# A transformer layer for 16 sequences: the first pair's step written out on its own, a second pair of banks for its maxima, and four value transfers a pair

**Profile.** One profiled execution on the slowest core, in us unless ns is written; L12 is line 12 of the kernel. 1 busy time (PEld: TensorE's weight loads), 2 busy tenths in 40 slices (PEclk: granted clock), 3 DMA queues, 4 the chain that ended last, 5 costly groups with the idle time before them and its releaser, 6 DMA issues.

```text
span 500.4 us, 16474 instructions
## 1 busy us (share of the span) xinstructions
PE 403.1 (81%) x7007; PEld 279.0 (56%) x7007; DVE 301.3 (60%) x832; ACT 262.2 (52%) x361; POOL 202.3 (40%) x237
## 2 busy tenths in 40 slices
PE   1447575899979897899889997989789986988696
PEld 1223343475746665576646564666557663756476
DVE  4465455665757666765866585756685575456323
ACT  2205123647575657557573747565755654373351
POOL 6515373443564084516453355507451636100000
PEclk9858675799999999999999999999999998799889
DMA  7532420233014211421033302430141200000000
GB/s 229 148 86 66 114 67 9 63 95 87 3 55 127 68 25 56 118 52 49 5 106 83 83 4 55 127 76 15 36 126 39 54 3 24 2 3 3 21 3 21
DMA packets 32849, 30.10 MB, mean 60 GB/s; under 512 B 4341, under 2 KB 28424, under 8 KB 32648
## 3 DMA queue, kind: packets, MB, share of 16 engines
q1 hardware_dynamic: 32776, 29.05, 21.8%
HBM read 4.52 MB, written 2.10 MB: 13 GB/s over the span
## 4 chain that ended last, share of the span: by engine, by line
PE 40%; DVE 28%; ACT 14%; issue 8%; DMA 5%; SPq 3%; POOL 1%; ACTq 0%; DVEq 0%; POOLq 0%
PE down L1087 10%; DVE neg_max L692 9%; PE up L1075 8%; ACT probs L547 5%; DMA q_stack<-maxT 3%; DVE acc L805 3%; DVE rsum L736 3%; PE score L992 3%; PE max L951 3%; PE att L1009 3%; PE max L959 2%; ACT xn L505 2%; PE att L1026 2%; PE score L985 2%; ACT L547 2%
## 5 line engine op out<-in xcount | busy, mean ns | idle before, releaser
L470 POOL TENSOR_TENSOR p_sum<-p_sum,probs 128x256 f32<-128x256 f32 (+2 forms) x120 | 107.9, 899 | 57.7 <-ACT probs L547 43.8
L692 DVE TENSOR_REDUCE neg_max<-max 128x4 f32<-128x1024 f32 (+3 forms) x93 | 97.3, 1046 | 56.0 <-PE max L959 55.9
L547 ACT ACTIVATE probs<-score 128x1024 f32<-128x1024 f32 (+1 forms) x80 | 75.0, 937 | 79.1 <-PE score L992 78.9
L1087 PE MATMUL down<-w_sb,hidden 128*128 128x128 f32 x720 | 92.6, 282 | 6.2 <-DVE acc L805 6.2
L1087 PEld LDWEIGHTS down<-w_sb,hidden 128*128 128x128 f32 x720 | 85.2, 194 | 13.0 <-issue 8.5
L553 ACT ACTIVATE hidden<-up,b_col 128x512 f32<-128x512 f32 x87 | 58.9, 687 | 42.6 <-PE up L1075 42.4
L805 DVE SCALAR_TENSOR_TENSOR acc<-down,combine,acc 128x128 f32<-128x128 f32 x180 | 50.6, 344 | 44.5 <-PE down L1087 44.5
L470 POOL TENSOR_TENSOR p_sum<-probs 128x896 f32<-128x896 f32 x15 | 31.3, 2090 | 91.9 <-ACT probs L547 91.9
L1009 PE MATMUL att<-probs,v_diag 128*32 128x64 f32 (+7 forms) x1024 | 54.9, 309 | 1.1 <-DVE yT L739 1.1
L1075 PE MATMUL up<-x_h,w_h 128*128 128x512 f32 x87 | 42.6, 490 | 3.9 <-DVE v_tok L683 2.0
L1009 PEld LDWEIGHTS att<-probs,v_diag 128*32 128x32 f32 x1024 | 31.0, 112 | 20.2 <-issue 10.8
(11 more groups left out here) (146 smaller groups left out, 612.1 us busy)
## 6 DMA issues: line engine op xcount, KB each, us to landing
v_diag<-v_tok SPq DMA_DIRECT2D x128, 64.0 KB, 2.0
q_stack<-q_parts SPq DMA_DIRECT2D x48, 128.0 KB, 2.4
k_stack<-k_parts SPq DMA_DIRECT2D x48, 128.0 KB, 2.4
xs<-L_attn_x SPq DMA_DIRECT2D x8, 256.0 KB, 3.4
layer_out<-acc SPq DMA_DIRECT2D x8, 256.0 KB, 2.5
q_stack<-q_stack SPq DMA_DIRECT2D x8, 128.0 KB, 3.4
w_f<-L_ffn_W SPq DMA_DIRECT2D x1, 768.0 KB
w_sb<-L_ffn_W SPq DMA_DIRECT2D x1, 768.0 KB
```

The source lines that it names most:

```text
L470: pool.tensor_tensor(total, sofar, new, ALU.add).then_inc(key_sums, 1)
L547: nc.scalar.activation(probs[:, u, :, 0:WIDTHS[u]], score_ps[:, :, 0:WIDTHS[u]], ACT.Exp, scale=SCALE).then_inc(exps, 1)
L692: nc.vector.tensor_reduce(neg_max[:, b * NQ + qt, :].rearrange("p (r m) -> p r m", r=NR)[:, :, m:m + n], banks[u % len(banks)][:, :, 0:n * ...
L1087: last = mm(banks[e % len(banks)][:, t * C:t * C + C], hidden[:, (e * CH + c) % HIDS, t * P:t * P + P], w2_sb[:, e * CH + c, :], start=(c ...
```

**Starting point.**

- time, median of 3: 504.12 us
- time of the profiled execution: 502.2 us
- its span in the trace: 500.4 us
- TensorE matmul busy: 403.1 us (81%)
- VectorE busy: 301.3 us (60%)
- ScalarE busy: 262.2 us (52%)
- GpSimd busy: 202.3 us (40%)
- mean granted TensorE clock: 0.928
- first score product, first step: 37.16 us

**Computes.**

```python
def layer(x):                                   # x: [16, 256, 128], float32
    x = x + attention(layernorm(x))             # 16 heads of 8, causal, rotation by head index
    x = x + experts(layernorm(x))               # 6 experts, hidden 256, top 2, exact gelu
    return x

q, k, v = split(x @ W_attn + b_attn)            # q, k rotated by an angle that depends on the head
att = softmax(where(causal, q @ k.T / sqrt(8), -inf))
y = (att @ v) @ W_proj + b_proj

w, idx = top_k(x @ Wg + bg, 2); w = softmax(w)
out = sum over the two experts of w * (gelu(x @ W1[e] + b1[e]) @ W2[e] + b2[e])
```

**Modification.** Step 0 leaves the loop and is written out on each engine. The bank pairs for up-projections become one tensor (`up_pair`), so that maxima can alternate over two or three pairs of banks; pair 1's normalisation, transposes, q, k and v come ahead of or into pair 0's maxima, and the second half's maxima begin behind the first half's. In this step the key sums of the second half are added by VectorE instead of GpSimd. The values of a pair go by 4 transfers instead of 16; for this the tokens are put in another order in `xnT` (by the output order of the transposes), and the q and k products put them back by the order in which they write. A small activation at the start loads ScalarE's table early, and `load_x(1)` is issued ahead of the weights.

```diff
--- before.py
+++ after.py
@@ -161,6 +161,7 @@
         neg_one = sb("neg_one", [P, TT])
         eps = sb("eps", [P, TT])
         wait_pad = sb("wait_pad", [1, 1])
+        table_pad = sb("table_pad", [P, 1])
         bg_row = sb("bg_row", [1, 8])
         bg_col = sb("bg_col", [8, 1])
 
@@ -173,6 +174,7 @@
         rstd = sb("rstd", [P, TT])
         center = sb("center", [P, TT])
         xn = sb("xn", [P, TT, C])
+
         xnT = sb("xnT", [P, TOK])
         q_parts = sb("q_parts", [P, 3, TOK], BF16)
         k_parts = sb("k_parts", [P, 3, TOK], BF16)
@@ -221,10 +223,15 @@
 
 
         score_ps = bank("score", [P, NR, 512])
-        up_ps = [bank("up0", [P, 512]), bank("up1", [P, 512])]
+        up_pair = bank("up", [P, NR, 512])
+        up_ps = [up_pair[:, 0, :], up_pair[:, 1, :]]
         max_ps = bank("max", [P, NR, 512])
         att = bank("att", [P, 512])
         down = bank("down", [P, 512])
+
+
+        second_banks = [score_ps, max_ps, up_pair, max_ps, up_pair, max_ps]
+        third_banks = [up_pair, max_ps] * 3
 
         last_up = [up_ps[0], score_ps[:, 0, :], score_ps[:, 1, :], max_ps[:, 0, :]]
         last_down = [down, att]
@@ -305,7 +312,7 @@
         GATE_STEPS = 9
         NSP, NVP, NMP, NKP = 2 * NSU, 2 * NVU, 2 * NMAX, 2 * NKS
 
-        STACK_IN, SHIFT_IN, V_IN = 16 * (2 * TERMS + 1), 16 * NR, 16 * G * (P // KB)
+        STACK_IN, SHIFT_IN, V_IN = 16 * (2 * TERMS + 1), 16 * NR, 16 * G
         NC_DMA, NWA_DMA, NW_DMA = 1, 2, 9
         x_pairs = x.rearrange("(n s) (t p) c -> n p (s t) c", s=2, p=P)
         out_pairs = out.rearrange("(n s) (t p) c -> n p (s t) c", s=2, p=P)
@@ -341,6 +348,7 @@
             sp.dma_start(cst[:, :], const).then_inc(loaded_c, 16)
             sp.dma_start(wa[:, :], w_attn).then_inc(loaded_wa, 16)
             sp.dma_start(bqk_row[:, :], row(b_attn)[:, 0:2 * C]).then_inc(loaded_wa, 16)
+            load_x(1)
             sp.dma_start(bv[:, :], row(b_attn)[:, 2 * C:3 * C].to_broadcast([P, C])).then_inc(loaded_w, 16)
             sp.dma_start(bp[:, :], row(b_proj).to_broadcast([P, C])).then_inc(loaded_w, 16)
             sp.dma_start(wp[:, :], w_proj).then_inc(loaded_w, 16)
@@ -358,7 +366,7 @@
                     if terms[t] == n:
                         sp.dma_start(stacks[p % 2][t:P:STEP, :, :], parts[:, n, :]).then_inc(stack_in[p % 2], 16)
 
-            def front(p):
+            def front_top(p):
 
                 if p > 1:
                     sp.wait_ge(scores, NSP * (p - 1))
@@ -366,7 +374,10 @@
                 else:
                     sp.wait_ge(stacks_set, 2 * p + 2)
                 sp.dma_start(q_stack[p % 2][TERMS:P:STEP, :, :], q_stack[p % 2][TERMS + 1:P:STEP, :, :]).then_inc(stack_in[p % 2], 16)
-                for n in range(3):
+
+            def front_parts(p, lo=0, hi=3):
+
+                for n in range(lo, hi):
                     sem_of = (qk_first, qk_second, qk_third)[n]
                     sp.wait_ge(sem_of, 2 * p + 1)
                     stack(p, q_stack, q_parts, Q_TERMS, n)
@@ -377,9 +388,8 @@
 
                 sp.wait_ge(v_ready, p + 1)
                 reuse(sp, pv, NVP * (p - 1))
-                for q in range(P // KB):
-                    for i in (0, 2, 1, 3):
-                        sp.dma_start(v_diag[p % 2][KB * i:KB * i + KB, q, :, :], v_tok[KB * q:KB * q + KB, i, :, :]).then_inc(v_in, 16)
+                for i in (0, 2, 1, 3):
+                    sp.dma_start(v_diag[p % 2][KB * i:KB * i + KB, :, :, :], v_tok[:, i, :, :]).then_inc(v_in, 16)
 
             def shift(p, b):
 
@@ -397,7 +407,8 @@
                 if p + 2 < PAIRS:
                     load_x(p + 2)
                 if p + 1 < PAIRS:
-                    front(p + 1)
+                    front_top(p + 1)
+                    front_parts(p + 1)
                 shift(p, 1)
                 if p + 1 < PAIRS:
                     values(p + 1)
@@ -406,11 +417,18 @@
                 if p:
                     store(p - 1)
 
-            load_x(1)
-            front(0)
+            front_top(0)
+            front_parts(0)
             values(0)
+            front_top(1)
+            front_parts(1, 0, 1)
             shift(0, 0)
-            for p in range(PAIRS):
+            front_parts(1, 1, 3)
+            values(1)
+            load_x(2)
+            shift(0, 1)
+            shift(1, 0)
+            for p in range(1, PAIRS):
                 step(p)
             store(PAIRS - 1)
             sp.wait_ge(stored, 16 * PAIRS)
@@ -487,13 +505,19 @@
 
 
             pool.memset(v_tok[:, :, :, :], 0.0).then_inc(v_set, 1)
+            pool.wait_ge(xn_ready, 1)
+            front_root(1)
             front_third(0)
             pool.memset(k_stack[1][:, :, :].bitcast(F32), two_ones).then_inc(stacks_set, 1)
             pool.memset(q_stack[1][:, :, :].bitcast(F32), 0.0).then_inc(stacks_set, 1)
             pool.wait_ge(loaded_w, 16 * NW_DMA)
             residual(0)
-            front_root(1)
-            for p in range(PAIRS):
+            front_third(1)
+            add_keys(0, 0, 0, NKS)
+            front_root(2)
+            inverse_root(moments2, x2_moments, var_eps2[:, :], x2_var, rstd2[:, :], x2_rstd, center2[:, :], x2_center, 0)
+            residual(1)
+            for p in range(1, PAIRS):
                 step(p)
 
 
@@ -615,6 +639,8 @@
                     exp(p + 1, 1)
                 first_half(p)
 
+            act.wait_ge(pool_consts, 5)
+            nc.scalar.activation(table_pad[:, :], eps[:, 0:1], ACT.Identity)
             front_norm(0)
             act.wait_ge(bias_ps, 1)
             nc.scalar.activation(bqk[:, :], att[:, 0:2], ACT.Copy).then_inc(bias_cols, 1)
@@ -622,17 +648,32 @@
             front_x(0)
             front_qk(0, 0)
             front_qk(0, 1)
+            front_norm(1)
             act.wait_ge(bias_ps, 2)
             nc.scalar.activation(b1_col[:, :], att[:, 8:8 + NCH], ACT.Copy).then_inc(bias_cols, 1)
             nc.scalar.activation(bg_col[:, :], att[0:8, 32:33], ACT.Copy).then_inc(bias_cols, 1)
             nc.scalar.activation(wg_h[:, :], wg_f[:, :], ACT.Copy).then_inc(w_split, 1)
             nc.scalar.activation(w1_h[:, :, :], w1_f[:, :, :], ACT.Copy).then_inc(w_split, 1)
+            front_x(1)
+            front_qk(1, 0)
+            front_qk(1, 1)
             act.wait_ge(bias_cols, 3)
             max_rows(0, 0)
-            exp(0, 0)
-            exp(0, 1)
+            for n in range(NSU):
+                exp(0, n)
+            max_rows(0, 1)
+            exp(0, 5)
+            exp(0, 6)
+            exp(0, 7)
+            max_rows(1, 0)
+            exp(0, 8)
+            exp(0, 9)
+            exp(1, 0)
+            second_norm(0)
+            exp(1, 1)
+            first_half(0)
             act.wait_ge(dve_consts, 4)
-            for p in range(PAIRS):
+            for p in range(1, PAIRS):
                 step(p)
             f = PAIRS - 1
             gate_rows(f)
@@ -722,7 +763,7 @@
                     new = probs[:, u, :, c0:c1].rearrange("p r (g q) -> p r g q", q=T - KB * j)
                     total = p_sum[:, b, :, KB * j:T].rearrange("p (r g) q -> p r g q", r=NR)[:, :, g0:g1, :]
                     if n == 0:
-                        dve.wait_ge(sums_ps, 2 * p + b - 1)
+                        reuse(dve, sums_ps, 2 * p + b - 1)
                         sofar = probs[:, 0, :, :].rearrange("p r (g q) -> p r g q", g=2)[:, :, :, KB:T]
                     else:
                         dve.wait_ge(key_sums, NKP * p + NKS * b + n)
@@ -874,6 +915,8 @@
             nc.vector.tensor_copy(mask_q[:, :, :], cst[:, None, C_MQ:C_MQ + QB].to_broadcast([P, 4, QB])).then_inc(dve_consts, 1)
             nc.vector.tensor_copy(mask_k[:, :, :], cst[:, None, C_MK:C_MK + KB].to_broadcast([P, 3, KB])).then_inc(dve_consts, 1)
             nc.vector.memset(logitsT[:, :], 0.0).then_inc(dve_consts, 1)
+            dve.wait_ge(x_center, 1)
+            front_stats(1)
             dve.wait_ge(bias_cols, 1)
             front_qk(0, 0)
             front_qk(0, 1)
@@ -888,9 +931,26 @@
             nc.vector.tensor_tensor(w1_l[:, :, :], w1_f[:, :, :], w1_h[:, :, :].bitcast(F32), ALU.subtract).then_inc(w_split, 1)
             maxima(0, 0, 0, NMAX, banks=(max_ps, score_ps))
             max_cut(0, 0)
-            front_stats(1)
-            maxima(0, 1, 0, 1)
-            for p in range(PAIRS):
+            maxima(0, 1, 0, 1, banks=second_banks)
+            front_qk(1, 0)
+            front_qk(1, 1)
+            maxima(0, 1, 1, 2, banks=second_banks)
+            front_v(1)
+            maxima(0, 1, 2, 4, banks=second_banks)
+            first_sums(0, 0)
+            maxima(0, 1, 4, NMAX, banks=second_banks)
+            max_cut(0, 1)
+            maxima(1, 0, 0, NMAX, banks=third_banks)
+            max_cut(1, 0)
+            outputs(0, 0)
+            first_sums(0, 1)
+            add_keys(0, 1)
+            maxima(1, 1, 0, 1)
+            front_stats(2)
+            outputs(0, 1)
+            residual(0)
```

(74 more changed lines are left out.)

**Forecast.** The prediction took a serial chain, not an engine, to bound the first step. It summed 12 us at the second half's shift, 4 behind it, less 2 for stalls, to 14 us saved, giving 490 us, range 485 to 497.

**Outcome.** The edit saved 1.3% of the run time.

The changed kernel takes 498.14 us (median of four, 493.99 to 499.18), the kernel before 504.31 us on the same chip: a ratio of 0.9868 with a 95% interval of 0.9839 to 0.9897, so 5 to 8 us less. The forecast was 490 us (485 to 497). The profiled execution of the changed kernel is the slowest of its four (499.18 us, span 497.4 us), that of before lies 2.1 us under its median (502.2 us, span 500.4 us), so the two traces lie only 3 us apart.

A forecast was written before the change was run, and what follows sets the result against it.

The forecast's parts named there:

- 12 us at the second half's shift: First step: with two bank pairs the second half's shift is sent at 46 instead of 58 us, saving 12 us.
- 4 more behind it: Between shift and last reciprocal: pair 1's reductions move into waiting time, key sums go to VectorE; worth 3 to 5 us.
- less 2 for stalls: First step, TensorE: in-order stalls may take 2 us of the gain back.
- a serial chain: First step: VectorE's maxima, their way into the query stack, scores, sums and reciprocal set its end; no engine is the limit.
- the second half's maxima may start behind the first half's: First step: with two bank pairs they start before the first half's scores; VectorE reaches about 44 us after its cut.
- VectorE adds nine key sums in an estimated 5 us: First step: GpSimd's second round of key sums (0.9 us each, 2.1 the first) goes to VectorE, estimated 5 us.
- the early table load: Opening: it takes 1.28 us from the opening, of which little survives.
- the tail behind the reciprocal stays: First step, behind the last reciprocal: the tail is unchanged.
- The twelve transfers saved per pair: SyncE's queue: twelve fewer value transfers per pair free it, but later steps don't wait for it.
- strided writes of the q and k products: Eight pairs' transposes and q/k products: if quadrupled, about 70 us more, ending near 560 us; slower kernel given 0.04.

The follow-up runs named there:

- both edits: Changed kernel with pair 1's value transfers issued behind both next shifts and VectorE's last first-step outputs ahead of the next reduction and statistics: 491.26 us, ratio 0.9758.
- the transfers alone: Kernel before with only the four value transfers a pair and the token order they need: 503.37 us, ratio 0.9997.

**Why the direction was right and the size was not.**

The change took the kernel from 504.3 to 498.1 us, a ratio of 0.9868 (0.9839 to 0.9897), where 490 us were forecast. The main cause of the gain is the second pair of banks in the first step. (The maxima of a half are filled into a bank pair, reduced, cut in three parts, and transposed in the bank pair `max`, which the next half's fills need too.) With one pair in its place, and the fills that had stood ahead of TensorE's transposes of the cut behind them, the kernel took 501.3 us, a ratio of 0.9946 (0.9921 to 0.9972), 3.9 us more. What the second pair gives is less an alternation of fills and reductions (four reductions of pair 1 waited 3.2 us with one pair and 2.7 with two) than a first fill ahead of the transposes: the first reduction of pair 1 started at 47.83 instead of 53.64 us. The remaining 2 to 3 us were not isolated.

The sum of the forecast was 12 us at the second half's shift, 4 more behind it, less 2 for stalls, 14 us in all at the last reciprocal of the first step. The traces show 5.0 us at the shift and a loss of 3.2 behind it, 1.8 us in all (74.68 instead of 76.46 us). The spans of the two profiled executions differ by 3.0 us and the medians by 6.2; the rest of the medians' difference is seen in no trace.

- *"The first step is bound by a serial chain, not by an engine, and the second half's maxima may start behind the first half's."* Right. VectorE was busy 7.93 instead of 3.86 us from 30 to 40 us, and the second half's last reduction ended at 45.30 instead of 55.00 us.
- *"That sends the second half's shift 12 us earlier."* This step failed: it was sent at 53.06 us instead of 58.03, 5.0 us earlier, where 46 us had been forecast. The last reduction ended at 45.3 us, where the forecast had 43, and the cut behind it took 2.6 instead of 0.8 us. The larger miss came then, from a wait that the sum had at nothing. TensorE stopped for 4.25 us inside one unit of value products, with nothing to wait for but its own instructions; a packet of instructions, the only one from 40 to 50 us, came between 48 and 49 us and TensorE went on at 50.96, behind 1 MB of value transfers that SyncE had issued from 38.61 us and that kept the DMA engines full. With the same transfers issued behind the shifts, the packet came between 44 and 45 us, the stop was gone, the shift was sent at 48.30, and the kernel took 494.5 us. That is 9.7 us earlier than before the change, so 2.3 of the 12 us were still missing. Four transfers instead of sixteen let SyncE hand over pair 1's 1 MB in 3.5 instead of 11.5 us, and I had counted that as harmless; whether sixteen in the same place would have held the instructions back too was not run.
- *"Behind that shift 4 us more are won, less 2 for stalls."* This failed too. From sending the shift to the last reciprocal went 21.6 us, against 18.4 before the change and 16.4 by the forecast. VectorE's order puts pair 1's next reduction and pair 2's statistics ahead of that reciprocal, and the reduction's fill stands behind the row sums on TensorE: the row sums were done at 70.9 us, and the reciprocal started at 74.68. With the outputs ahead of both, it started at 70.84, 17.5 us behind the shift, and the kernel took 496.1 us; even so, of the 2 us that the forecast had won behind the shift, 0.9 are there.
- *"VectorE adds nine key sums in an estimated 5 us."* They took 5.9 us (63.88 to 69.78) and started only behind pair 1's six reductions and the first reciprocal. Giving them back to GpSimd was no gain: 500.1 us, with the last reciprocal where it was.
- *"Of the 1.28 us that the early table load takes from the opening little survives, and the tail behind the reciprocal stays."* Right. The first reduction starts 1.4 us earlier (24.63 instead of 26.05), the first score product 0.4 us (36.72 instead of 37.16). From the last reciprocal to pair 1's next shift went 33.5 us, against 34.1 before.
- *"The twelve transfers saved per pair gain nothing in later steps; strided writes of the q and k products could cost."* The first half is right and the feared cost is nil: with this part alone the kernel took 503.4 us, a ratio of 0.9997 (0.9982 to 1.0012), with the products at 705 and 651 ns as before. In the first step of the new order such transfers, issued ahead of the shift, did have a price, the stop above.
- With both flaws taken out, late transfers and early outputs, the kernel took 491.3 us, a ratio of 0.9758 (0.9732 to 0.9785), 11.9 us less than before on the same chip. So two costs of the new order had held the gain back (4.9 and 3.2 us alone, 6.2 together at pair 1's next shift). That this is close to the 14 us of the forecast is in part luck: in the trace the shift was sent at 50.33 us, where the forecast had 46, and the last reciprocal started at 67.81 us, 8.7 us earlier than before and not 14; the spans differ by 8.7 us too (491.7 and 500.4).

**What to carry to other kernels.**

When transfers are merged so that they are issued faster, ask what else the DMA engines carry in that stretch: instructions come through them too, and a bulk move that nobody waits for yet belongs behind the small urgent one. Whether issuing them faster does the harm, or only their place, was not separated here. An engine's written order counts as much as the buffers: before a new order is priced, look at every piece that stands ahead of the one that ends the chain, and at whether its input exists by then. A second bank for a fill-and-reduce loop can save at most the wait for a fill (0.75 to 0.96 us here) per unit; in the half that was compared it saved only 0.5 us over four units, because TensorE's other work stood between the fills in any case. Its larger worth was that the next half's first fill need not wait until the bank's other use, the transposes, is over (2.7 us).

**What the runs showed of the hardware.**

**Instructions behind data.** The page of the changed kernel counts 55 instruction packets with 0.90 MB, 16 KB each. The Trainium skill, "Advanced Engine Details and Errata", section "ISA Cache", gives a cache line of 16 KB for 256 instructions, and the trace agrees on the size. The Trainium skill, "DMA: Bandwidth & Descriptors", section "Queues, rings and completion order", says that each DMA engine takes its queues in turn, a packet at a time. In the traces the packet came 4 us later with the value transfers ahead of it than without them. When the request for it was made, they don't show: if it was made as early as without the transfers, the instructions waited far longer than a packet of data takes (0.17 us, an estimate from the 826 packets that took 107.3% of 16 engines' 8 us), and the measurement decides; if the request itself came late, the rule stands.

**A merged transfer loads the engines more.** The values of a pair are 1 MB either way. In the transfer list of before and of after (KB each, median us from issue to landing):

```profile
v_diag<-v_tok SPq DMA_DIRECT2D x128, 64.0 KB, 2.0
```

```profile
v_diag<-v_tok SPq DMA_DIRECT2D x32, 256.0 KB, 6.5
```

From 91 us to the end the DMA share rises from 0.19 to 0.24 for the same 51 GB/s, with the new order of the steps and, just so, with the transfers alone. Why the merged ones keep the engines busy longer is not shown.

**VectorE's smallest operations grow beside GpSimd.** While GpSimd's key sums ran (42.67 to 50.84 us), the cut of the second half's maxima, four operations of 128 x 32, looked so in the changed kernel:

```profile
45.34 0.67 DVE L744 CAST max_parts<-neg_max 128x32 bf16<-128x32 f32 x1
...
46.04 0.19 DVE L746 TENSOR_TENSOR max_rest<-neg_max,max_parts 128x32 f32<-128x32 f32 x1
46.27 1.42 DVE L748 CAST max_parts<-max_rest 128x32 bf16<-128x32 f32 x1
...
47.72 0.19 DVE L750 TENSOR_TENSOR max_parts<-max_rest,max_parts 128x32 bf16<-128x32 f32 x1
```

The same four took 0.18, 0.19, 0.18 and 0.19 us in the first half, with GpSimd idle; which of them is hit changes from run to run (0.62 and 1.52 us with both edits). The Trainium skill, "SBUF — State Buffer", section "Terms", says that VectorE and GpSimd share one pair of ports and that the one without the lock is blocked for a full instruction of the other. The traces agree. Pair 1's cut took 0.9 us in the changed kernel, with GpSimd idle (60.77 to 61.62 us), and 2.7 us in the same kernel with the second half's key sums on GpSimd, which then ran beside it. Two of its four operations there, and below them the two instructions of GpSimd that ran at the time (start and duration, from the chain of waits):

```profile
60.87 0.49 DVE L747 TENSOR_TENSOR max_rest<-neg_max,max_parts 128x32 f32<-128x32 f32 x1
...
61.61 1.70 DVE L751 TENSOR_TENSOR max_parts<-max_rest,max_parts 128x32 bf16<-128x32 f32 x1
```

```profile
60.85 0.47 POOL p_sum L488
...
61.46 1.81 POOL p_sum L488
```

Each of the two ends 0.04 us behind GpSimd's instruction. In the second half of the changed kernel it made the cut 1.7 us longer, which the stop of TensorE hid; without the stop it is on the chain.
